# Attention on one core: value products of two quarters at a time, twice a group

## The edit

The value products of a quarter were issued in the following quarter, between its first and second pair of shifted scores, four times a group. Now those of quarters 0 and 1 are issued together in quarter 2, and those of quarters 2 and 3 together in quarter 0 of the next group. After the last group two blocks are left instead of one.

```diff
                         if ahead(i, 2):
                             scores(i + 2, (g + 2) % G, n + (g + 2) // G, 2 * s + k)
-                        if k == 0 and s > 0:
-                            values(i, g % 2, s - 1)
-                        elif k == 0 and not first:
+                        if k == 0 and s == 2:
+                            values(i, g % 2, 0)
+                            values(i, g % 2, 1)
+                        elif k == 0 and s == 0 and not first:
+                            values(i - 1, (g - 1) % 2, 2)
                             values(i - 1, (g - 1) % 2, 3)
                     if s == 0 and ahead(i, 1):
                         turn_max(i + 1, (g + 1) % 2)
...
             rows(pe, group)
+            values(NG - 1, 1, 2)
             values(NG - 1, 1, 3)
             turn_out(NG - 1, NG)
```

## The computation

```python
HEADS = 16
HEAD_DIM = DIM // HEADS
Q = (content @ Wq).reshape(b, n, HEADS, HEAD_DIM)
K = (content @ Wk).reshape(b, n, HEADS, HEAD_DIM)
V = (content @ Wv).reshape(b, n, HEADS, HEAD_DIM)
scores = jnp.einsum('bqhd,bkhd->bhqk', Q, K) / math.sqrt(HEAD_DIM)
alpha = jax.nn.softmax(scores, axis=-1)
causal = jnp.tril(jnp.ones((n, n), dtype=bool))
alpha = jnp.where(causal, alpha, jnp.zeros((), dtype=alpha.dtype))
Y = jnp.einsum('bhqk,bkhd->bqhd', alpha, V).reshape(b, n, d)
```

## Baseline

| what | before |
|---|---|
| median of 3 runs | 7955.49 us |
| profiled execution's own time | 7952.85 us |
| its span | 7951.1 us |
| TensorE matmuls busy, whole span | 6810.9 us (86%) |
| VectorE / ScalarE / GpSimd busy, whole span | 4658.0 / 3848.2 / 3024.5 us |
| in the 200 us from 5800, inside the attention: TensorE busy | 194.75 us |
| VectorE / ScalarE / GpSimd busy there | 154.41 / 127.91 / 57.25 us |
| granted TensorE clock there | 1.00 |

### One profiled run, no edit

How to read it: one execution, slowest core, us unless ns; L and a number is a source line. 1 busy time by engine, 2 the same in 40 slices (tenths; PEclk the granted TensorE clock), 3 DMA queues, 4 the chain that set the end, 5 groups by cost and what they waited for, 6 DMA issues and landing times. The chain is left out here.

```text
span 7951.1 us, 159892 instructions
## 1 busy us (share of the span) xinstructions
PE 6810.9 (86%) x56168; PEld 3699.7 (47%) x56168; DVE 4658.0 (59%) x7366; ACT 3848.2 (48%) x6068; POOL 3024.5 (38%) x3050
## 2 busy tenths in 40 slices
PE   6777599999999999988619979899999999873599
PEld 3444255555555555545416645333333333341366
DVE  4656466666666666656551136677777777654411
ACT  3444355555555555545432134466666666544211
POOL 0000377777777777731113400022222222222243
PEclk9999899999999999989959999899999999986699
DMA  8666622422333223125401136533333333252111
GB/s 105 140 147 145 106 45 43 61 43 40 46 56 45 44 44 59 29 55 172 130 21 52 55 119 204 152 82 87 82 87 83 85 84 84 74 166 75 41 55 43
DMA packets 1263316, 653.13 MB, mean 82 GB/s; under 512 B 665302, under 2 KB 1244380, under 8 KB 1261404
## 3 DMA queue, kind: packets, MB, share of 16 engines
q1 hardware_dynamic: 1244508, 597.32, 33.7%
q0 software_dynamic: 18432, 50.36, 2.0%
HBM read 360.37 MB, written 285.54 MB: 81 GB/s over the span
## 5 line engine op out<-in xcount | busy, mean ns | idle before, releaser
L304 DVE TENSOR_TENSOR acc<-acc,state 128x1024 f32<-128x1024 f32 x1024 | 1262.4, 1233 | 500.8 <-PE acc L222 500.8
L319 ACT ACTIVATE state<-acc 128x1024 f32<-128x1024 f32 x1024 | 1048.0, 1023 | 1013.8 <-PE acc L250 1001.0
L1891 DVE TENSOR_REDUCE atmx<-atqp 128x2 f32<-128x1024 f32 x1024 | 1252.6, 1224 | 403.8 <-PE atqp L1810 350.4
L1945 ACT ACTIVATE atal<-atkp 128x512 f32<-128x512 f32 x2048 | 1114.2, 599 | 681.3 <-PE atkp L1819 679.9
L250 PE MATMUL acc<-dm,kr 64*128 64x256 f32 x8192 | 1128.8, 391 | 0.2 <-DVE dm L306 0.2
L193 POOL TENSOR_SCALAR kz<-kbuf,negq 128x512 f32<-128x512 f32 x256 | 653.9, 2554 | 643.2 <-PE acc L250 620.2
L250 PEld LDWEIGHTS acc<-dm,kr 64*128 64x128 f32 x8192 | 784.9, 187 | 69.7 <-issue 2.1
L199 POOL TENSOR_SCALAR kr<-krow,rowaq 128x512 f32<-128x512 f32 x512 | 790.2, 1573 | 0.0
L1789 POOL TENSOR_SCALAR_AFFINE_SELECT atlow<-atal 128x512 f32<-128x512 f32 x512 | 324.7, 634 | 1213.5 <-ACT atal L1945 1213.5
L1819 PE MATMUL atkp<-atqk 99*128 99x512 bf16 x2048 | 692.5, 387 | 53.5 <-DMA atqk<-atrow 3.6
L306 DVE TENSOR_TENSOR dm<-ret,colm 128x256 f32<-128x256 f32 x1024 | 435.4, 425 | 410.9 <-PE ret L232 410.9
(11 more groups left out here) (351 smaller groups left out, 9963.1 us busy)
## 6 DMA issues: line engine op xcount, KB each, us to landing
qk_dram<-prparts SPq DMA_DIRECT2D x384, 128.0 KB
atqk<-qk_dram SPq DMA_DIRECT2D x256, 192.0 KB, 2.9
atqk<-qk_dram SPq DMA_DIRECT2D x256, 128.0 KB, 2.8
v_rows_dram<-parts SPq DMA_DIRECT2D x32, 768.0 KB, 4.2
b_rows_dram<-parts SPq DMA_DIRECT2D x32, 768.0 KB, 6.7
rows<-v_rows_dram SPq DMA_DIRECT2D x64, 384.0 KB
rows<-b_rows_dram SPq DMA_DIRECT2D x128, 192.0 KB
xt<-in_L_attn_a_x_dram SPq DMA_DIRECT2D x32, 512.0 KB, 7.2
```

The lines of the kernel that those rows point to most:

```text
L304: nc.vector.tensor_tensor(acc[:, u], acc[:, u], state[:, par, u], ALU.mult).then_inc(scaled_ready[u], 1)
L319: nc.scalar.activation(state[:, 1 - par, u], acc[:, u], ACT.Tanh).then_inc(state_ready[u], 1)
L1891: nc.vector.tensor_reduce(mx[:, e, 0, 2 * c:2 * c + 2], qp[:, c % 2], AX_X, ALU.max, negate=True).then_inc(mx_done, 1)
L1945: nc.scalar.activation(al[:, s, h], kp[:, w % 2], ACT.Exp).then_inc(ex_done, 1)
```

## Forecast, written ahead of the run

TensorE's order, paced by two shifted-score buffers, was taken to bound the kernel. About 0.6 us lost in one half and 0.35 won in the other, net 0.2 in 128 groups, cost some 26 us: 7982 us, range 7938 to 8025.

## Measured

Change in run time: +0.68%.

After the change the kernel takes 8007.87 us (median; 8005.66 to 8012.49), before it 7954.09 us: ratio 1.0068, 95% interval 1.0051 to 1.0086. It is slower by about 54 us, or 0.42 us in each of 128 groups.

What follows compares the result with a forecast made beforehand.

Steps and rivals of the forecast that it cites:

- TensorE's order: Where the change acts: TensorE's order bounds the kernel, two shifted-score buffers set the rhythm, and one quarter lasts 3.54 us.
- The half with the transposes: First half of a group: copy, transposes waiting for the cast, then products take 7.7 us against 7.08, about 0.6 lost.
- The copy: ScalarE's output copy, until now hidden under products, falls between exponentials that TensorE needs, at about 0.4 us.
- the wait for the cast: Output transposes wait for VectorE's row cast, ending 3.84 us after the pair; TensorE arrives some 0.2 us before that.
- The half without transposes: Second half of a group: four pairs, then two product blocks, take 6.70 us against 7.08, about 0.35 us won.
- the switch between scores and products that falls away: Second half of a group: merging products saves about 0.2 us (estimate), bringing 6.90 us to 6.70.
- The sum: Both halves together: net loss of 0.2 us a group, estimated, in 128 groups, some 26 us.
- The way to the other side: Transposes hardly wait, merged blocks save 0.25 us or more; group gains 0.2 us, near 7930 us; faster-by-over-0.2% chance 0.21.

## Looking back

### Why the prediction was right in its direction and small in its size

The main cause: with all the products moved, the half of a group that holds the transposes of the output has no block of products left under which its side work fits, and above all these transposes wait for VectorE's cast of the row. With that cast alone put one row maximum earlier the kernel took 7967.27 us, 40.6 us less than the changed kernel. That is the largest share of what moving the products out of this half costs, 77.8 us, measured as the whole change (8007.87 us) against the change made only in the half without transposes (7930.08 us, which is 25.7 us faster than before). ScalarE's output copy counts 22.9 us more once the cast is early: with cast and copy both earlier the kernel took 7944.33 us. The 14.3 us that are left agree with the trace of that kernel, where the half takes 7.20 us against 7.08 for two quarters before. That is 0.36 us more than its merged half without transposes (6.84 us): the copy still delays the second pair of shifted scores by 0.19 us, and the four transposes put 0.42 us between the third pair and the fourth, of which 0.25 us comes back before the products. No run takes these two apart.

**What bounds it.** The prediction said that TensorE's order bounds the attention, with a rhythm set by two score buffers and the exponentials that free them. The traces agree: TensorE's busy time of a whole group is 13.79 us before and after, and its idle time grew from 0.37 to 0.75 us.

**The half with the transposes.** It was to go from 7.08 to about 7.7 us, because the transposes wait for the cast. It went to 7.71. The cast ends 3.84 us behind the half's first pair, as it was read from the kernel before, and the wait was shown by moving the cast: with it early the transposes start 0.44 us behind the plain scores ahead of them, with it late 0.73 us. These 0.29 us are two parts. TensorE could have started the transposes 0.14 us before the cast ended (0.2 was named), and it started them 0.15 us after that (0.2 was set). Behind them the transposes took 0.46 us, the pair and scores 0.96 us and the products 2.30 us, where 0.45, 0.95 and 2.25 were set; small errors cancelled, and none moved this half by more than 0.05 us.

**The copy.** The prediction named about 0.4 us for it but let the cast set the length of the half, and the pair behind it did come 1.47 us after the one ahead of it instead of 1.08. But this delay runs beside the wait for the cast and hides in it. Moving the copy alone two exponentials earlier made the kernel slower (8030.48 us, 22.6 us more), as it pushed the cast back by 0.2 us; the copy's cost can be seen only when the cast is out of the way.

**The half without transposes: the term that was mis-sized.** "6.70 against 7.08: about 0.35 us won" was measured as 6.84 us, so 0.24 us won. Two parts of it were off. The four pairs follow each other by 1.08, 1.15 and 1.08 us and not by 1.07 each; the third starts 0.44 us after the plain scores ahead of it (6018.82 to 6019.26), as the transposes did when nothing else held them. And the switch between scores and products that falls away is worth less than the 0.2 us estimated, for which no row was given: the two blocks together take 2.30 us, from 6021.57 to the next pair at 6023.87, against 2 x 1.22 = 2.44. The timeline of TensorE alone, in the changed kernel:

```profile
6017.03 0.60 PE L1819 MATMUL atkp<-atqk 99*128 99x512 bf16 x2
...
6018.11 0.88 PE L1819 MATMUL atkp<-atqk 99*128 99x512 bf16 x2
6018.82 0.60 PE L1810 MATMUL atqp<-atqk 96*128 96x512 bf16 x2
6019.26 0.81 PE L1819 MATMUL atkp<-atqk 99*128 99x512 bf16 x2
...
6020.34 0.87 PE L1819 MATMUL atkp<-atqk 99*128 99x512 bf16 x2
...
6021.57 0.64 PE L1831 MATMUL atpo<-atal,atone 128*32 128x256 f32 x8
...
6022.45 0.40 PE L1838 MATMUL atpo<-atlow,atv 128*32 128x128 f32 x8
6022.67 0.40 PE L1831 MATMUL atpo<-atal,atone 128*32 128x128 f32 x8
...
6023.53 0.40 PE L1838 MATMUL atpo<-atlow,atv 128*32 128x128 f32 x8
6023.87 0.60 PE L1819 MATMUL atkp<-atqk 99*128 99x512 bf16 x2
```

From the start of a block's last eight products to the start of the next block it is 0.22 us (6022.45 to 6022.67), to scores, which go over all 128 columns, 0.34 us (6023.53 to 6023.87). The Trainium skill, in "TensorEngine Tiling (Array Packing)", section "Key Properties", says that a change of tiling mode drains TensorE; the longer start of the scores fits that, at 0.12 us here, though no run separates a drain from the wait and the first weight load.

**The sum.** By the prediction's own terms a group loses 0.6 - 0.35 = 0.25 us; it wrote 0.2, and so 26 us. With the measured halves the period goes from 14.16 to 14.54 us, 0.38 us, and 128 x 0.38 = 49 us of the 54 measured. Nearly all of the rest lies ahead of the attention's groups: in the two profiled runs, 54.9 us apart, the stretch from the first shifted scores to the last grew by 49.7 us (1809.7 to 1859.3 us), and it starts 4.4 us later (5114.9 and 5119.3 us), behind code that is the same in both. The net loss came from a difference of two larger terms, so an error of 0.1 us in the smaller one moved the sum by nearly half.

**The way to the other side.** The prediction named transposes that hardly wait and a larger gain per merge, near 7930 us. Taking the wait away does not get there: 7967.27 us with the cast early, 7944.33 us with the copy early too, and a merged half won 0.24 us where the transposes were not in it. A time of 7930.08 us came another way, by merging only in the half without transposes.

### What to carry to other kernels

Work that hides under a block hides in one place: before a block is moved, list what ran beside it on the other engines (here a copy, a cast and the transposes that wait for it) and ask where each will end. When two holds run side by side, removing one alone can show nothing or a loss, as the copy did here (moved two exponentials earlier it was 22.6 us slower alone, 22.9 us faster after the cast was moved); test them one by one and together. And a change that does the same thing in two places can win in one and lose in the other: half of this one gains 25.7 us.

### What the runs showed that was not expected

A wait of TensorE can be put down to "issue" although another engine sets it: in the changed kernel the weight loads of the transposes stood 0.59 us with that label, and with the copy alone moved the wait of the transposes' matmuls was put down to the cast (0.52 us). With the cast moved the wait was gone and the kernel 40.6 us faster, which settled it.

The first exponential after a block of products left little room. With the copy alone moved ahead of it, the copy started 0.49 us before that exponential (6002.19 to 6002.68) and delayed the next pair by 0.19 us, and that delay reached the end of the half in full (7.91 us after 7.71), along scores, maximum and cast.
